# Group statistics from a Gram matrix, paired reconstruction chunks, and one exchange of both image halves in an attention and depthwise convolution kernel

**Profiler page.** How to read it: one execution, slowest core, us unless ns; L and a number is a source line. 1 busy time by engine, 2 the same in 40 slices (tenths; PEclk the granted TensorE clock), 3 DMA queues, 4 the chain that set the end, 5 groups by cost and what they waited for, 6 DMA issues and landing times.

```text
span 764.9 us, 16452 instructions; the slowest of 8 cores (750.5 to 764.9 us)
## 1 busy us (share of the span) xinstructions
PE 634.1 (83%) x7055; PEld 333.2 (44%) x7055; DVE 508.5 (66%) x887; ACT 382.1 (50%) x499; POOL 185.4 (24%) x132
## 2 busy tenths in 40 slices
PE   0437889899998977879988979999888977999994
PEld 0315847373223444334434763765223443434441
DVE  3889584574456889977559885737676779942222
ACT  0466341222325776765765852212344786775553
POOL 1333020212003545430210401102203446430000
PEclk9956999998559999999998999999969998899997
DMA  8700100022562234222236220003472212202222
GB/s 257 246 0 1 31 30 3 1 79 64 163 164 64 55 68 145 61 94 110 73 148 220 84 85 1 3 3 111 146 210 65 55 42 51 55 0 111 111 111 110
DMA packets 28410, 65.55 MB, mean 86 GB/s; under 512 B 5898, under 2 KB 14130, under 8 KB 26930
## 3 DMA queue, kind: packets, MB, share of 16 engines
q1 hardware_dynamic: 27760, 64.35, 26.9%
q10 hardware_dynamic: 578, 0.15, 0.1%
HBM read 35.82 MB, written 17.83 MB: 70 GB/s over the span
## 4 chain that ended last, share of the span: by engine, by line
DVE 41%; PE 38%; issue 8%; ACT 7%; DMA 4%; POOL 2%; DVEq 0%; ACTq 0%; POOLq 0%
PE banks L1347 13%; DVE banks L955 10%; PE banks L1231 4%; DVE feat L997 4%; PE banks L1320 4%; PE banks L1290 3%; DVE bn_s L774 3%; PE banks L1278 3%; PE banks L1289 3%; PE banks L1266 2%; DVE pad L917 2%; DMA pad<-x 2%; DVE small L825 2%; DVE work L842 2%; DVE small L797 2%
## 5 line engine op out<-in xcount | busy, mean ns | idle before, releaser
L1347 PE MATMUL banks<-pix,w 128*128 128x512 f16 x768 | 172.3, 385 | 3.7 <-ACT work L613 3.3
L1320 PE MATMUL banks<-pad,diag 64*64 64x512 f16 x624 | 154.0, 401 | 20.5 <-ACT work L613 14.3
L1322 PE MATMUL banks<-att,diag 64*64 64x512 f16 x624 | 154.2, 401 | 0.0
L1324 PE MATMUL banks<-att,diag 64*64 64x512 f16 x624 | 154.1, 401 | 0.0
L1326 PE MATMUL banks<-pad,diag 64*64 64x512 f16 x624 | 154.1, 401 | 0.0
L1347 PEld LDWEIGHTS banks<-pix,w 128*128 128x128 f16 x768 | 75.5, 100 | 95.2 <-issue 5.6
L1320 PEld LDWEIGHTS banks<-pad,diag 64*64 64x64 f16 x624 | 67.0, 112 | 91.2 <-issue 31.5
L955 DVE SCALAR_TENSOR_TENSOR banks<-feat,small,banks 128x1024 f32<-128x1024 f32 (+1 forms) x80 | 101.4, 1272 | 1.2
L519 POOL TENSOR_TENSOR pix<-work,pix 128x1024 f16<-128x1024 f32 x32 | 68.2, 2132 | 99.0 <-ACT pix L621 99.0
L629 ACT ACTIVATE att<-banks,c,i 128x512 f32<-128x512 f32 x64 | 49.3, 776 | 60.0 <-PE banks L1347 47.9
L600 ACT ACTIVATE pad<-feat,small 128x1024 f16<-128x1024 f32 (+2 forms) x32 | 36.0, 1142 | 64.6 <-PE banks L1326 54.2
(11 more groups left out here) (185 smaller groups left out, 1114.9 us busy)
## 6 DMA issues: line engine op xcount, KB each, us to landing
stage<-x SPq DMA_DIRECT2D x32, 512.0 KB, 4.9
y<-feat SPq DMA_DIRECT2D x64, 256.0 KB, 2.2
att<-pad SPq DMA_DIRECT2D x128, 82.5 KB, 2.1
pad<-x SPq DMA_DIRECT2D x3, 2048.0 KB, 9.3
stage<-x SPq DMA_DIRECT2D x2, 2048.0 KB, 9.5
stage<-x SPq DMA_DIRECT2D x2, 1024.0 KB, 9.0
att<-x SPq DMA_DIRECT2D x1, 2048.0 KB, 22.7
feat<-x SPq DMA_DIRECT2D x1, 2048.0 KB, 22.6
```

The lines of the kernel that those rows point to most:

```text
L1320: mm(out[1][0:H], diag[0:H, t % 2, ws, i, 0, :], img16[0:H, xs, r + HR:r + ROWS, dx:dx + WW], start=first, stop=end)
L1322: mm(out[1][H:P], diag[0:H, t % 2, ws, i, 1, :], swap[0:H, k_sw, xs, dy:dy + HR, dx:dx + WW], start=first, stop=end)
L1324: mm(out[0][0:H], diag[H:P, t % 2, ws, i, 1, :], swap[H:P, k_sw, xs, dy:dy + HR, dx:dx + WW], start=first, stop=end)
L1347: ins = mm(pw_ps[n], w16[:, t, ws, u * P:(u + 1) * P], hid[:, j, t, hs, :], start=(t == 0 and ws + hs == 0), stop=(t == T - 1 and ws == 1))
```

**Old kernel.**

| | before |
|---|---|
| median of 3 runs | 762.64 us |
| profiled execution | 766.63 us, span of its slowest core 764.9 us |
| TensorE matmul busy | 634.1 us (83%) |
| VectorE busy | 508.5 us (66%) |
| ScalarE busy | 382.1 us (50%) |
| GpSimd busy | 185.4 us (24%) |
| chain that ended last | VectorE 41%, TensorE 38%, issue 8%, ScalarE 7%, DMA 4%, GpSimd 2% |
| granted clock of this core | 0.914 of full speed |

**Computes.**

```python
def _L0_conv_ref(feats, bases):            # feats 16 x 512 x 64 x 64, bases 1 x 512 x 64
    f = feats.reshape(B, C, H * W)
    b = _l2norm(bases, axis=1)
    for _ in range(3):
        attention = softmax(einsum('bcn,bck->bnk', f, b), axis=2)
        attention_normed = attention / (EPS + sum(attention, axis=1))
        b = _l2norm(einsum('bcn,bnk->bck', f, attention_normed), axis=1)
    return einsum('bck,bnk->bcn', b, attention)

def _L1_conv_ref(x, ...):
    h = depthwise_conv_3x3(x, dw_w) + dw_b
    h = prune(relu(bn(h)), 4.0)            # a channel whose largest value is below 4.0 becomes 0
    h = conv_1x1(h, pw_w) + pw_b
    return prune(relu(bn(h)), 0.001)

# _gn: group norm, 32 groups of 16 channels, mean and variance over the group and all pixels
x = x + _L0_conv_ref(_gn(x), bases)
x = x + _L1_conv_ref(_gn(x), dw_w, dw_b, bn1..., pw_w, pw_b, bn2...)
```

**Patch.** The sums of the attention over pixels are now matmuls with a column of ones, beside the update's matmuls. Mean and variance of the second norm come from the Gram matrix of the attention, its product with the bases, and the first norm's statistics; so they are there once for all four tiles, and row sums, squares and the per-tile variance steps are gone. The reconstruction goes in pairs of chunks, 5 pairs ahead of the first depthwise piece and 11 inside the pieces. ScalarE writes a piece of the next tile's image after its own piece's output and no longer before it, VectorE's low half is one piece closer, and both halves of a piece cross in two transfers and not in four, with TensorE waiting for both halves. GpSimd builds the first two diagonal weights between attention rounds.

```diff
+    LEAD = NR + 1
+
+    PAIR_BANK = [(0, 2, 6, 0, 2)[q] if q < LEAD else 6 for q in range(NQ)]
+    PAIR_FREE = [q - 2 if 3 <= q <= LEAD else max(q, 0) if q > LEAD else 0 for q in range(NQ)]
...
-                sp.wait_ge(ihi_ok, nth(ihi_ok, b, n + 1))
+                sp.wait_ge(img_ok, nth(img_ok, b, n + 1))
                 sp.wait_ge(rim_ok, nth(rim_ok, b, n + 1))
                 if n >= SWAP_SLOTS:
                     sp.wait_ge(dwp_ok, nth(dwp_ok, b, n - SWAP_SLOTS + 1))
-                sp.dma_start(swap[0:H, k, 0], img16[H:P, 0, r + HR:r + ROWS + 2, :]).then_inc(sw_hi[k], 16)
-                sp.dma_start(swap[H:P, k, 0], img16[0:H, 0, r:r + HR + 2, :]).then_inc(sw_hi[k], 16)
-                sp.wait_ge(img_ok, nth(img_ok, b, n + 1))
-                sp.dma_start(swap[0:H, k, 1], img16[H:P, 1, r + HR:r + ROWS + 2, :]).then_inc(sw_lo[k], 16)
-                sp.dma_start(swap[H:P, k, 1], img16[0:H, 1, r:r + HR + 2, :]).then_inc(sw_lo[k], 16)
+                sp.dma_start(swap[0:H, k], img16[H:P, :, r + HR:r + ROWS + 2, :]).then_inc(sw_in[k], 16)
+                sp.dma_start(swap[H:P, k], img16[0:H, :, r:r + HR + 2, :]).then_inc(sw_in[k], 16)
...
+                    if s < 2:
+                        diagonals(s)
+
+
+                pool.wait_ge(c_var, nth(c_var, b, 1))
+                pool.tensor_tensor(s_c, var_c, mhalf_c.to_broadcast([P, T]), ALU.pow).then_inc(c_pow, 1)
...
-            def squares(b, t):
-                act.wait_ge(c_nmg, nth(c_nmg, b, t + 1))
-                act.activation(pix32[:, :, t, :], feat[:, t, :].rearrange("p (j m) -> p j m", m=MM),
-                               ACT.Square, bias=nmg[t], accum_out=sq[t]).then_inc(c_sq, 1)
-
-
-            def image(b, t, j):
-                if j == 0:
-                    act.wait_ge(c_pow, nth(c_pow, b, t + 1))
-                if t == 0 and j == 0:
+            def image(b, n):
+                t, j = n // NR, n % NR
+                if n == 0:
+                    act.wait_ge(c_pow, nth(c_pow, b, 1))
                     act.wait_ge(a_lov, nth(a_lov, b, T))
                     act.wait_ge(a_lop, nth(a_lop, b, T))
+                act.wait_ge(x1_ok, nth(x1_ok, b, n + 1 + int(j < NR - 1)))
...
-                    image(b, t + 1, j)
...
+                if t + 1 < T:
+                    image(b, n + NR)
...
-            def total(b, n, g):
-                dve.wait_ge(att_ok, nth(att_ok, b, n + 1))
-                dve.tensor_reduce(asum[:, g, :], attn[g % 2].rearrange("p i k -> p k i"), AX.X,
-                                  ALU.add).then_inc(asum_ok, 1)
+            def totals(b, s):
+                dve.wait_ge(up_ok, nth(up_ok, b, s + 1))
+                dve.tensor_copy(sum_sb, sum_ps).then_inc(scp_ok, 1)
+
+
+            def take_gram(b):
+                dve.wait_ge(gram_ok, nth(gram_ok, b, 1))
+                dve.tensor_copy(gram, q_ps).then_inc(gramc_ok, 1)
+
+
+            def spread_x(b):
+                dve.tensor_tensor(sd_a, var_at, s_at, ALU.mult).then_inc(sd_ok, 1)
+                dve.wait_ge(sd_ok, nth(sd_ok, b, 1))
+                dve.tensor_tensor(neg_a, nb_at, sd_a, ALU.mult).then_inc(sd_ok, 1)
+
+
+            def gram_product(b):
+                dve.wait_ge(gb_ok, nth(gb_ok, b, 1))
+                dve.wait_ge(base_ok, nth(base_ok, b, STAGES))
+                dve.tensor_tensor(prod, gb_ps, base, ALU.mult).then_inc(prod_ok, 1)
+
+
+            def take_moments(b):
+                dve.wait_ge(mom_ok, nth(mom_ok, b, 1))
+                dve.tensor_copy(mom, mom_ps).then_inc(momc_ok, 1)
+
+
+            def variance_c(b):
+                dve.wait_ge(sd_ok, nth(sd_ok, b, 2))
+                dve.wait_ge(gmom_ok, nth(gmom_ok, b, 1))
+                dve.tensor_scalar(shift, gmom_ps[:, 0:T], INV_N / (BASE_SCALE * ATTN_SCALE), None, ALU.mult)
+                dve.tensor_tensor(cross, gmom_ps[:, T:2 * T], sd_a, ALU.mult)
+                dve.scalar_tensor_tensor(square, gmom_ps[:, 2 * T:3 * T], INV_N / (BASE_SCALE * ATTN_SCALE) ** 2,
+                                         var_at, ALU.mult, ALU.add).then_inc(comb_ok, 1)
+                dve.wait_ge(comb_ok, nth(comb_ok, b, 1))
+                dve.tensor_tensor(mean, shift, neg_a, ALU.subtract)
+                dve.tensor_tensor(shift2, shift, shift, ALU.mult)
+                dve.scalar_tensor_tensor(cross, cross, 2.0 * INV_N / ATTN_SCALE, square,
+                                         ALU.mult, ALU.add).then_inc(comb_ok, 1)
+                dve.wait_ge(comb_ok, nth(comb_ok, b, 2))
+                dve.tensor_tensor(var_c, cross, shift2, ALU.subtract).then_inc(c_var, 1)
...
+            def add_x(b, q):
+                t, j = q // NR, q % NR
+                px = slice(j * CH, (j + 1) * CH)
+                dve.wait_ge(xr_in[j], nth(xr_in[j], b, t + 1))
+                dve.wait_ge(rec_ok, nth(rec_ok, b, q + 1))
                 dve.scalar_tensor_tensor(
-                    feat[:, t, j * MM:(j + 1) * MM], mm_ps[(t * NC + j) % 6] if t * NC + j < PRE else rc_ps,
-                    1.0 / (BASE_SCALE * ATTN_SCALE), stage[:, j * MM:(j + 1) * MM], ALU.mult, ALU.add,
-                    accum_out=sums[t][:, j:j + 1]).then_inc(x1_ok, 1)
...
+                    feat[:, t, px].rearrange("p (a m) -> p a m", m=MM), pair_ps[q], 1.0 / (BASE_SCALE * ATTN_SCALE),
+                    stage[:, px].rearrange("p (a m) -> p a m", m=MM), ALU.mult, ALU.add).then_inc(x1_ok, 1)
...
-                    c = PRE + 2 * n + i
-                    if i < 2 and c < T * NC:
-                        add_x(b, c // NC, c % NC)
-                    if i == 1 and n in (0, 3, 7):
-                        var_c_(b, (n + 1) // NR + 1)
-                    if i == 1 and n in (4, 8):
-                        params_c(b, n // NR + 1)
-                if t + 1 < T:
-                    if n == 0:
-                        params_c(b, 1)
-                    image_low(b, t + 1, j)
-                if n == 0:
-                    mean_c(b, 2)
-                if n == 4:
-                    mean_c(b, 3)
-                if n == 3:
-                    sum_c(b, 3)
+                        tap_v[:, t, k // 3:k // 3 + 1], acc, ALU.mult, ALU.add).then_inc(tap_ok, 1)
+                if NR <= n + NR - 1 < T * NR:
+                    image_low(b, n + NR - 1)
+                if n + LEAD < NQ:
+                    add_x(b, n + LEAD)
...
+                gram_product(b)
+                add_x(b, 0)
+                take_moments(b)
+                variance_c(b)
+                add_x(b, 1)
+                params_c(b)
+                rim_c(b, 0)
+                add_x(b, 2)
+                image_low(b, 0)
+                rim_c(b, 1)
+                add_x(b, 3)
+                image_low(b, 1)
+                rim_c(b, 2)
+                rim_c(b, 3)
+                image_low(b, 2)
+                add_x(b, 4)
+                image_low(b, 3)
...
+                    mm(sum_ps, a_hl[:, nt].rearrange("p s k -> p (s k)"), ones16,
+                       start=(nt == 0), stop=(nt == NT - 1), skip_group_check=True)
...
+            def gram_a(b):
+                for nt in range(NT):
+                    both = a_hl[:, nt].rearrange("p s k -> p (s k)")
+                    ins = mm(q_ps, both, both, start=(nt == 0), stop=(nt == NT - 1))
+                ins.then_inc(gram_ok, 1)
+
+
+            def gram_base(b):
+                pe.wait_ge(base_ok, nth(base_ok, b, STAGES))
+                pe.wait_ge(gramc_ok, nth(gramc_ok, b, 1))
+                pe.wait_ge(aTa_ok, nth(aTa_ok, b, 2))
+                mm(gb_ps, gram, base, start=True, stop=True).then_inc(gb_ok, 1)
+
+
+            def moments(b):
+                pe.wait_ge(prod_ok, nth(prod_ok, b, 1))
+                for t in range(T):
+                    ch = slice(t * P, (t + 1) * P)
+                    mm(mom_ps[:, t:t + 1], base[:, ch], sum_sb, start=True, stop=True)
+                    mm(mom_ps[:, T + t:T + t + 1], upd[0:K, ch], den[0:K], start=True, stop=True)
+                    ins = mm(mom_ps[:, 2 * T + t:2 * T + t + 1], prod[:, ch], one_c, start=True, stop=True)
+                ins.then_inc(mom_ok, 1)
+
+
+            def group_moments(b):
+                pe.wait_ge(momc_ok, nth(momc_ok, b, 1))
+                mm(gmom_ps, gavg[:], mom, start=True, stop=True).then_inc(gmom_ok, 1)
+
+
+            def recon(b, q):
+                t, j = q // NR, q % NR
+                if PAIR_FREE[q] > 0:
+                    pe.wait_ge(x1_ok, nth(x1_ok, b, PAIR_FREE[q]))
+                for h in range(2):
+                    o, i = pair_ps[q][:, h, :], 8 * j + 4 * h
+                    mm(o, bT[:, 0, t * P:(t + 1) * P], aT[:, i:i + 4, :], start=True, stop=False)
+                    ins = mm(o, bT[0:K, 1, t * P:(t + 1) * P], aT[0:K, i:i + 4, :], start=False, stop=True)
+                ins.then_inc(rec_ok, 1)
...
-                pe.wait_ge(ihi_ok, nth(ihi_ok, b, n + 1))
+                pe.wait_ge(img_ok, nth(img_ok, b, n + 1))
```

(90 more changed lines are left out.)

212 lines of the change are left out of this document (60 added, 152 removed).

**Predicted.** Where the change acts, order more than one engine was taken as the bound. Gains of 33 us (stretch), 18 us (pieces) and 13 us (rounds) sum to 64 us: 762.6 becomes about 698 us, range 676 to 718 us.

**Outcome.** The edit saved 5.3% of the run time.

The kernel takes 721.05 us, the median of 4 runs (719.52 to 725.94), against 762.66 us before (759.76 to 763.55): a ratio of 0.9472, with a 95% interval of 0.942 to 0.9523. In three of the experiments further down (the longer lead, the four transfers, the later statistics) some executions were disturbed, with one die at a lower clock, and their times are those of the undisturbed executions alone, three, two and one.

What follows compares the result with a forecast made beforehand.

Steps and rivals of the forecast that it cites:

- the stretch between reconstruction and first depthwise piece: Ahead of the first depthwise piece, both images: no more wait for whole tiles, 36 us left of 69.1 us, gain 33 us.
- the pieces: Twelve depthwise pieces: squares, parameters and ScalarE's holding back leave, 78 us in place of 87.5, gain 18 us in all.
- the attention rounds: Attention rounds: VectorE loses 24 reductions, 16 counted or 17 us, less 4 us for added matmuls, gain 13 us.
- a lump of 4 us: Deducted from the attention rounds' 17 us: cost of added column matmuls and the Gram matmuls ahead of the transposes.
- The strongest other way: Depthwise pieces: TensorE at half clock through most, some 35 us an image more, about 770 us; slower by over 0.5%: 0.03.

**Why the prediction was wrong.**

It forecast 698 us, from 33 us in the stretch between reconstruction and first depthwise piece, 18 us in the pieces and 13 us in the attention rounds, 64 us in all. The kernel takes 721.05 us, 41.6 us less than before. It is faster, as forecast, for the two reasons that carried most of the sum, but two of the three terms were far too large: by the median core the stretch gained 19.9 us, the pieces 14.5 us and the rounds lost 0.4 us.

**The main cause of the gain.** The statistics of the second norm no longer wait for whole reconstructed tiles, so the kernel can start the depthwise pieces behind 5 pairs of chunks instead of 12, and ScalarE no longer holds up a finished piece. The median stretch fell from 29.4 and 30.0 to 20.4 and 19.1 us, the pieces from 99.0 and 98.1 to 91.2 and 91.4 us. With twelve pairs ahead again and all else as changed the kernel took 749.96 us, 28.9 us more, of which nearly half was the exchange of the first piece held up in the DMA queue behind the reloads of the input; with ScalarE writing the next tile's image ahead of a piece's own output again it took 741.5 us, 20.4 us more. The two parts don't add to 41.6 us, since each works on what the other leaves: under ScalarE's old order, with the pairs now inside the pieces, the pieces took 101.5 us, longer than before the change, but the kernel was still 21 us faster than before. So the rest of the change pays without the new order, and about twice as much with it.

**The stretch: right in kind, its size before misread.** The step took 69.1 us as what both stretches cost before and 36 us as what would be left. What is left was nearly right, 39.5 us by the median core. But the 69.1 us came from the slowest core of one execution, whose first image ran at a granted clock of 0.55 in that stretch; it took 38.9 us there where the other seven cores took 28.9 to 30.3 us. By the median core both images cost 59.4 us, so the gain was 19.9 us and not 33. The low clock of one core in one execution isn't a cost that the change is known to remove.

**What bound the stretch before.** The prediction had it wait for the statistics of whole tiles. On an ordinary core the chain before is mostly a row of matmuls: 24 chunks, each with a filler matmul that keeps TensorE busy. It stood idle for statistics for 2.8 us of 29.1 us. Behind that wait the clock fell to half in 11 of the 16 stretches (eight cores, two images), and in the three that kept the full clock the stretch took 25.1 us in place of some 29.4. After the change 26 fillers are still in the queue, and the first piece starts 2.4 to 5.9 us after its data has come, so the new statistics aren't the path. They aren't far from it: made 3.3 us later they were the path on every core, though the first piece moved by only 0.2 to 1.8 us. That early statistics matter mainly because they let the queue be short is argued from this, as no run has the short lead with the old statistics.

**The pieces: near in size, for a reason that holds in part.** A gain of 9 us an image in twelve pieces was forecast, from 87.5 us. Those 87.5 us held fourteen pieces; twelve took 78.2 us, and take 69.8 us. The gain over all sixteen is 7.9 and 6.7 us, and it lies in the first five: 36.90 us became 28.70 us on one core. There TensorE used to wait 3.6 us for VectorE, in whose queue stood the parameters of the next tile, as the forecast had it; the other 4.6 us are the granted clock, 0.90 before and 1.00 now, which the forecast didn't count, so that its size came near is in part luck. Now TensorE runs through these pieces without a gap, 5.96 us from one to the next where a pair is reconstructed inside. ScalarE's new order, which the forecast counted as gain, is rather what keeps the later pieces from growing: with the old order back they take 10 us an image more.

**The attention rounds: this step failed.** It called VectorE the engine that bounds them, counted 16 of the 24 removed reductions of 1.048 us as gain, less 4 us for new matmuls, 13 us in all. The rounds took 73.6 us before and 73.8 us after. Three things ate the gain.

- TensorE was nearly as long a path. Before the change it stood idle for attention only twice between the update groups of a round, 0.63 and 1.08 us. Now the four groups follow each other without a pause, 3.00 us from one to the next where a group without a pause took 2.82 us before, as each carries eight matmuls with the column of ones. With the sums put back on VectorE the rounds grew by 1.8 us an image, 3.3 us where the clock was full in both, and the whole kernel to 729.4 us.
- GpSimd's diagonal weights, moved between the rounds, ran against VectorE's small addition there, which took 0.81 us in place of 0.16. In the Trainium skill, the page "SBUF — State Buffer", section "Who interferes with whom", says that a VectorE instruction with two inputs in SBUF contends with a GpSimd instruction that reads SBUF. The same page of the Trainium skill, section "Summary: rules for kernel authors", says that the second one to issue fully blocks until the first finishes. The trace agrees: the addition has two such inputs, starts at 150.18 us on one core, 0.14 us behind the first of GpSimd's four multiplications of 0.9 us, and ends when that one does; with the weights built elsewhere it is back at 0.159 us.
- TensorE's pause between two rounds became longer by that, 1.67 us in place of 1.02, and behind 17 of 32 of them its clock was granted at 0.5, that is 1.2 GHz, when the logits began. A round's logits then took some 12.9 us in place of 11.37. How many of the 32 are hit is partly luck: four more kernels with exactly these rounds had 7, 9, 9 and 16. The rounds come in steps of 1.5 us from core to core, 72.3, 73.8 or 75.3 us, by how many of their two pauses ended so. With the weights built behind the rounds, all eight cores ran them in 70.9 us and the kernel took 717.94 us. So the column sums bring 2.7 us an image against the 73.6 us of before, and the weights between the rounds took 2.9 us away. The page "TensorE: Matmul & The Clock Gate" of the Trainium skill, section "What's actually happening", calls 1.2 GHz the state of an idle array. The trace agrees in that the half clock came behind the longer pause, at 17 of 32, and never behind the one of 1.02 us.

**Terms that the prediction didn't have.** The step from the last update to the reconstruction, which now holds the Gram matmuls, is 1.2 us an image longer (8.2 to 9.4 us); the forecast had it only inside a lump of 4 us. The stage behind the pieces gained 5.6 and 2.2 us. VectorE now ends the last piece 4.7 us behind TensorE where it was 8.4 us, on one core, so the pointwise convolution finds its input sooner; that this is all of the 5.6 us isn't shown. It partly made up for the rounds.

**The exchange** was left out of the sum, and rightly: with a piece's halves sent in four transfers again the kernel takes 720.49 us. Yet it isn't neutral where it acts. The pieces are 3.2 and 2.4 us shorter with four, and the stage behind them longer by 4.1 and 0.9 us.

**The strongest other way**, half the clock through most of the pieces, didn't come: the granted clock there is 1.00 in twelve pieces and 0.98 in all sixteen on the slowest core.

**What to carry to other kernels.**

Before a term is built on one stretch of a trace, read the same stretch on the other cores: here one core's low clock made a 29.4 us stretch look like 39.0 us. When work leaves the busiest engine of a stage, follow the second engine through the same stage first; its own queue caps the gain, here at 3.3 us an image where 6.5 were expected. An engine that works through a queue in order should finish what others wait for before it starts what must itself wait: that order alone was worth 20.4 us. A filler that keeps TensorE busy should end no later than the wait that it fills: here 3.1 us of them stand ahead of a first piece whose data is there.

**What the runs showed of the hardware that was not expected.**

Less than a microsecond of pause can decide over the clock, but not surely. TensorE's pause ahead of the transposes between two rounds is 1.02 us in the kernel before and in the run with the diagonal weights moved, and none of the 64 rounds of logits behind it began at the half clock. It is 1.67 us in the kernel after, where 17 of 32 did. With exactly the same rounds but another part of the kernel changed it was 7, 9, 9 or 16 of 32. With the column sums on VectorE it was 4 of 32; whether that is chance too or comes of its different work ahead of the pause wasn't tried.

A transfer of 165 KB that lands in a median of 2.8 us took 8.47 us when it was issued with four loads of 512 KB in flight, at a DMA share of 0.79.

A matmul with one moving column isn't free beside one of 512 columns with the same weights: eight of them stretched an update group from 2.82 to 3.00 us, start to start, some 22 ns each.
